# The last two key units of a fused S5, feed-forward and attention kernel, prepared in two parts by heads

### Which function is being tuned?

```python
q, k, v = jnp.split(x_mod @ qkv_w, 3, axis=-1)            # 256 channels each, 16 heads of 16
q = _rms(q, lnq_w)
k = _rms(k, lnk_w)                                        # per head
q, k = _rope(q, k, pos)                                   # q * cos + rot(q) * sin
scores = jnp.einsum('bhqd,bhkd->bhqk', q, k) / jnp.sqrt(Dh)
attn = jax.nn.softmax(scores, axis=-1)
attn_out = jnp.einsum('bhqk,bhkd->bhqd', attn, v)
```

### Which lines change?

Units 3 and 4 are split by heads. The first quad's heads (`LEAD`, 0 to 3) are scaled, turned and split on DVE, transposed by PE and copied by ScalarE. The other twelve are turned on GpSimd, and their parts are made by GpSimd and ScalarE; of these, heads 4 to 7 (`NEXT`) are transposed by PE inside the stream of maxima (two new "stack" entries, ahead of the first maximum of quad 1 over half 1) and copied by DVE, and heads 8 to 15 (`FAR`) by DMA for both units. There are eight early maxima instead of ten, the early part alternates between two banks instead of three, the key matmul of unit 4 is done in two parts (64 and 192 columns), and the value matmul of unit 4 goes to another bank. GpSimd's scaling of the last MLP weight comes after two of its shift steps instead of before.

```diff
-EARLY = 10
+EARLY = 8
...
-WARM_KEYS = (7, 3, 8, 8)
+WARM_KEYS = (7, 3, 5)
...
+        LEAD_STEPS = (8, 17)
...
+        HALVED = (UNITS - 2, UNITS - 1)
+        LEAD, NEXT, FAR, REST_HEADS = range(0, QD), range(QD, 2 * QD), range(2 * QD, NH), range(QD, NH)
...
+                    if MAX_ORDER[i][0] == 1 and MAX_ORDER[i][3] == 1 and MAX_ORDER[i - 1][3] == 0:
+                        blocks[-1] += [("stack", u) for u in HALVED]
...
-            for u in STACKED:
+            for u in (0, OWN_AT):
                 sp.wait_ge(low_done, u + 1)
                 for a in range(OT):
                     nc.sync.dma_start_transpose(stack_of(u, a, slice(0, P), 0, NH), split[:, u % 2, a * NH * P:(a + 1) * NH * P]).then_inc(STACKED[u], 16)
+            for u in HALVED:
+                sp.wait_ge(rest_low, u - HALVED[0] + 1)
+                for a in range(OT):
+                    at = (OT * FAR.start + a * len(FAR)) * P
+                    nc.sync.dma_start_transpose(stack_of(u, a, slice(0, P), FAR.start, NH), split[:, u % 2, at:at + len(FAR) * P]).then_inc(STACKED[u], 16)
 
...
+            def rest_turn(u):
+
+                st = Steps(pool, rest_steps, 6 * HALVED.index(u))
+                if u == UNITS - 1:
+                    pool.wait_ge(rest_scaled, 1)
+                else:
+                    pool.wait_ge(qn_done, u + 1)
+                for heads in (NEXT, FAR):
+                    src, turned_, other = scaled(u, heads), spread(ra, u, heads), spread(rb, u, heads)
+                    st(g.tensor_tensor(out=turned_, in0=src, in1=turn_factors(ropeA, u, heads, 0, DH), op=M))
+                    for lo, hi in ((0, e), (e, 0)):
+                        st(g.tensor_tensor(out=other[:, :, :, lo:lo + e], in0=src[:, :, :, hi:hi + e], in1=turn_factors(ropeB, u, heads, lo, lo + e), op=M))
+                st.wait()
+                g.tensor_tensor(out=groups(ra, u, REST_HEADS), in0=groups(ra, u, REST_HEADS), in1=groups(rb, u, REST_HEADS), op=AD).then_inc(rest_turned, 1)
+
+            def rest_left_over(u):
+
+                pool.wait_ge(rest_high, HALVED.index(u) + 1)
+                g.tensor_tensor(out=groups(r1, u, REST_HEADS), in0=groups(ra, u, REST_HEADS), in1=parts_at(u, REST_HEADS, 1), op=SU).then_inc(rest_left, 1)
+
+            def rest_low_part(u):
+
+                pool.wait_ge(rest_mid, HALVED.index(u) + 1)
+                g.tensor_tensor(out=parts_at(u, REST_HEADS, 2), in0=groups(r1, u, REST_HEADS), in1=parts_at(u, REST_HEADS, 0), op=SU).then_inc(rest_low, 1)
 
             rstd("ff", 3)
...
-            rotate(3)
-            turned_sum(3)
-            first_rest(3)
-            low_part(3)
-            rotate(4)
-
-            pool.wait_ge(low_last, 1)
+
+            pool.wait_ge(lead_steps, LEAD_STEPS[-1])
+            rest_turn(3)
+            rest_turn(4)
+            rest_left_over(3)
+            rest_left_over(4)
+            rest_low_part(3)
+            rest_low_part(4)
...
+            shift_split(1)
+            shift_split(2)
+            all_stacked(pool)
+            g.memset(w_g2[0:REST, MC - 1, :], 0.0).then_inc(pads_set, 1)
+            pool.wait_ge(pads_set, 1)
+            pool.wait_ge(ld_mlp, 16 * 5)
+            gated(w_g2, 3, MC)
+            shift_split(3)
...
+            def lead_parts(u):
+
+                st = Steps(dve, lead_steps, 0 if u == HALVED[0] else LEAD_STEPS[0])
+                e = DH // 2
+                reach(dve, low_done, u - 1)
+                if u == UNITS - 1:
+                    dve.wait_ge(last_rstd, 1)
+                    reach(dve, rope_done, rope_steps_before(u - 1))
+                    st(v.tensor_tensor(out=spread(qn, u, LEAD), in0=lead_keys(), in1=by_head(qrstd, LEAD), op=M))
+                    st.wait()
+                else:
+                    dve.wait_ge(qn_done, u + 1)
+                src, turned_, other = scaled(u, LEAD), spread(ra, u, LEAD), spread(rb, u, LEAD)
+                st(v.tensor_tensor(out=turned_, in0=src, in1=turn_factors(ropeA, u, LEAD, 0, DH), op=M))
+                for lo, hi in ((0, e), (e, 0)):
+                    st(v.tensor_tensor(out=other[:, :, :, lo:lo + e], in0=src[:, :, :, hi:hi + e], in1=turn_factors(ropeB, u, LEAD, lo, lo + e), op=M))
+                st.wait()
...
+                st(v.tensor_copy(parts_at(u, LEAD, high_slots(u)), whole.unsqueeze(2).to_broadcast([P, OT * QD, 3, DH])))
+                st.wait()
+                st(v.tensor_tensor(out=left, in0=whole, in1=parts_at(u, LEAD, 1), op=SU))
+                st.wait()
+                st(v.tensor_copy(parts_at(u, LEAD, mid_slots(u)), left.unsqueeze(2).to_broadcast([P, OT * QD, 2, DH])))
+                st.wait()
+                st(v.tensor_tensor(out=parts_at(u, LEAD, 2), in0=left, in1=parts_at(u, LEAD, 0), op=SU))
+
+            def last_key_sums(heads, step):
 
                 u = UNITS - 1
...
+                st(v.tensor_reduce(out=sums_of(qsum, heads), in_=groups(sq, u, heads), axis=AX.X, op=AD))
+                st.wait()
+                st(v.tensor_scalar(sums_of(qvar, heads), sums_of(qsum, heads), 1.0 / DH, RMS_EPS, M, AD))
+                st.wait()
+                st(v.reciprocal(sums_of(qrstd, heads), sums_of(qvar, heads)))
...
+            def rest_scale():
+
+                u = UNITS - 1
+                dve.wait_ge(last_rstd, 2)
+                v.tensor_tensor(out=spread(qn, u, REST_HEADS), in0=rest_keys(), in1=by_head(qrstd, REST_HEADS),
+                                op=M).then_inc(rest_scaled, 1)
...
-            qk_scale(3)
             ff_residual(3)
             norm_stats("k", 3)
-            qk_turn(3)
+            qk_scale(3)
+            lead_parts(3)
 
...
+            def stack_copy(bank, pos, u):
+
+                v.tensor_copy(key_rows(u, NEXT, slice(0, ST_ROWS)), by_tile(bank[0:ST_ROWS, :].bitcast(BF16))).then_inc(bank_used, 1)
...
-            stream(early[0:4])
-            high_one(3)
-            stream(early[4:6])
-            qk_sums(4)
-            stream(early[6:7])
-            qk_scale(4)
-            qk_turn(4)
-            qk_half_turn(4)
-            split_of_last()
-            stream(early[7:9])
-            stack_in(0)
-            stream(early[9:])
-            stack_in(1)
+            stream(early[0:1])
+            last_key_sums(LEAD, 0)
+            stream(early[1:2])
+            lead_parts(4)
+            stream(early[2:3])
+            last_key_sums(REST_HEADS, 3)
+            stream(early[3:4])
+            rest_scale()
+            stream(early[4:])
...
+            def rest_highs(u):
+
+                act.wait_ge(rest_turned, HALVED.index(u) + 1)
+                if u == HALVED[0]:
                     stacked(act, u - 2)
+                a.activation(parts_at(u, REST_HEADS, high_slots(u)), groups(ra, u, REST_HEADS).unsqueeze(2).to_broadcast([P, OT * len(REST_HEADS), 3, DH]),
+                             ACT.Copy).then_inc(rest_high, 1)
...
+            def rest_mids(u):
+
+                act.wait_ge(rest_left, HALVED.index(u) + 1)
+                a.activation(parts_at(u, REST_HEADS, mid_slots(u)), groups(r1, u, REST_HEADS).unsqueeze(2).to_broadcast([P, OT * len(REST_HEADS), 2, DH]),
+                             ACT.Copy).then_inc(rest_mid, 1)
...
-            other_highs(3)
-            squares(4)
-            mid_part(3)
-            roots(4)
+            lead_squares()
+            last_roots(LEAD, 1)
+            lead_stack(3)
+            rest_squares()
             query_in(1, 0)
             query_in(1, 1)
+            lead_stack(4)
+            last_roots(REST_HEADS, 2)
+            a.activation(warm[:, :], zeros_bf[:, 0:1], ACT.Exp)
             values_in(4)
-            other_highs(4)
-            other_mid(4)
-            stack_in(0)
-            stack_in(1)
-            a.activation(warm[:, :], zeros_bf[:, 0:1], ACT.Exp)
+            rest_highs(3)
+            rest_highs(4)
...
+            def head_rows(u, heads, half):
+
+                sp = split[:, u % 2, OT * P * heads.start:OT * P * heads.stop].rearrange("p (g r) -> p g r", r=P)
+                for i in range(OT * QD):
+                    ins = nc.tensor.transpose(half[:, i * P:(i + 1) * P], sp[:, i, 0:ST_ROWS], ident_bf[:, :])
+                return ins
+
+            def lead_rows(u):
+
+                n = HALVED.index(u)
+                pe.wait_ge(lead_steps, LEAD_STEPS[n])
+                reach(pe, lead_in, n)
+                head_rows(u, LEAD, lead_bank()).then_inc(lead_T, 1)
+
+            def stack_T(bank, u):
+
+                pe.wait_ge(rest_low, HALVED.index(u) + 1)
+                return head_rows(u, NEXT, bank[0:ST_ROWS, :].bitcast(BF16))
...
+                if m == 1 and half == 1:
+                    pe.wait_ge(bank_used, STREAM_AT["stack", UNITS - 1] + 1)
+                if m == 2 and half == 1:
+                    for u in HALVED:
+                        stacked(pe, u)
...
-            stream(early[0:2])
+            query_T(1, 0)
+            query_T(1, 1)
```

(162 more changed lines are left out.)

56 lines of the change are left out of this document (5 added, 51 removed).

### What does the profiler show before the change?

The page is one execution under the profiler, slowest core; times in us unless marked ns, Lnnn a source line. Parts: engine busy times, 40 slices in busy tenths (PEclk is TensorE's granted clock), DMA queues, the critical chain, the costliest instruction groups (busy, mean ns, idle before and its releaser), DMA issues.

```text
span 209.0 us, 3766 instructions; the slowest of 8 cores (206.8 to 209.0 us)
## 1 busy us (share of the span) xinstructions
PE 191.9 (92%) x1378; PEld 135.5 (65%) x1378; DVE 158.9 (76%) x368; ACT 116.0 (56%) x195; POOL 77.1 (37%) x113
## 2 busy tenths in 40 slices
PE   8997989798899998999799899798999999999994
PEld 2456677677799697689767565344455455644993
DVE  3989989778848598979898889899989968216222
ACT  6055963448518717662796675435675778754120
POOL 5128101668999758325752853106000000001000
PEclk9999999999999999999999999999999999999999
DMA  5999997100000000037009019290000000000001
GB/s 95 269 328 233 258 331 194 66 0 0 2 3 2 0 0 3 0 63 141 0 0 187 17 28 176 43 348 26 1 0 3 1 3 1 3 0 2 3 0 50
DMA packets 19586, 15.04 MB, mean 72 GB/s; under 512 B 13488, under 2 KB 17008, under 8 KB 19568
## 3 DMA queue, kind: packets, MB, share of 16 engines
q1 hardware_dynamic: 19568, 14.80, 27.8%
HBM read 11.38 MB, written 0.26 MB: 56 GB/s over the span
## 4 chain that ended last, share of the span: by engine, by line
PE 44%; DVE 33%; issue 9%; POOL 7%; ACT 4%; DMA 1%; POOLq 0%; SPq 0%; DVEq 0%; ACTq 0%
DVE pmax L1262 7%; PE P L2025 6%; PE P L1718 5%; PE P L2012 5%; PE P L1970 4%; PE P L1800 3%; POOL nrm L606 3%; PE P L1812 3%; PE P L1772 3%; PE P L2155 2%; DVE h_lo L1069 2%; DVE bn L847 2%; POOL s_buf L715 2%; PE P L1708 2%; PE P L1829 2%
## 5 line engine op out<-in xcount | busy, mean ns | idle before, releaser
L1262 DVE TENSOR_REDUCE pmax<-P 128x1 f32<-128x512 f32 x64 | 40.3, 681 | 3.4 <-PE P L1970 3.1
L1673 ACT ACTIVATE s_buf<-P 128x1024 f32<-128x1024 f32 x32 | 31.0, 1022 | 13.6 <-PE P L2012 13.6
L1718 PE MATMUL P<-zeros_bf 128*128 128x512 bf16 x97 | 27.3, 416 | 1.2 <-DVE zeros_bf L943 1.0
L1970 PE MATMUL P<-work,q_st 96*128 96x512 bf16 x64 | 20.6, 382 | 3.0 <-DVE pmax L1262 1.2
L1491 ACT ACTIVATE s_buf<-P,small 128x256 f32<-128x256 f32 x32 | 13.4, 470 | 12.6 <-PE P L1785 5.2
L1812 PE MATMUL P<-w_hi,h_hi 128*128 128x256 f32 x64 | 19.2, 300 | 0.0
L1718 PEld LDWEIGHTS P<-zeros_bf 128*128 128x128 bf16 x97 | 10.0, 106 | 13.1 <-issue 4.3
L1812 PE MATMUL P<-w_lo,h_hi 128*128 128x256 f32 x64 | 18.1, 283 | 0.0
L1812 PE MATMUL P<-w_hi,h_lo 128*128 128x256 f32 x64 | 18.1, 283 | 0.0
L1499 ACT ACTIVATE h_hi<-s_buf 128x512 fp32r<-128x512 f32 x16 | 9.8, 628 | 14.8 <-PE P L1812 14.6
L2025 PE MATMUL P<-s_buf,v_all 128*32 128x256 f32 x256 | 17.1, 385 | 0.2 <-ACT s_buf L1673 0.2
(11 more groups left out here) (255 smaller groups left out, 432.0 us busy)
## 6 DMA issues: line engine op xcount, KB each, us to landing
v_all<-in_L_cond_W SPq DMA_DIRECT2D x2, 1024.0 KB, 19.4
work<-in_L_cond_adaln_w SPq DMA_DIRECT2D x1, 1536.0 KB, 24.4
s_buf<-in_L_cond_w_w SPq DMA_DIRECT2D x2, 640.0 KB, 8.2
work<-in_L_cond_Wm SPq DMA_DIRECT2D x1, 768.0 KB, 9.7
w_qkv<-in_L_cond_qkv_w SPq DMA_DIRECT2D x1, 768.0 KB, 15.0
s_buf<-in_L_cond_w_w SPq DMA_DIRECT2D x1, 704.0 KB, 6.2
x_tok<-in_x SPq DMA_DIRECT2D x2, 256.0 KB, 5.5
work<-in_L_cond_Wm SPq DMA_DIRECT2D x1, 512.0 KB, 6.0
```

Source lines behind the costliest of these rows:

```text
L1262: v.tensor_reduce(out=pmax[:, m, hd, t, half:half + 1], in_=bank, axis=AX.X, op=ALU.max).then_inc(bank_used, 1)
L1673: a.activation(probs[:, b % PROBS, :], (P01, P23)[b % 2][:, :], ACT.Exp).then_inc(p_ready, 1)
L1718: mm(bank, zeros_bf[:, :], zeros_bf[:, :].unsqueeze(1).to_broadcast([P, BANK // P, P]), start=True, stop=True)
L1970: return mm(bank, q_st[0:SP_ROWS, h, t * P:(t + 1) * P], k_st[0:SP_ROWS, h, half * BANK:(half + 1) * BANK], start=True, stop=True)
```

### How fast was the old version?

| | before |
|---|---|
| time, median of 3 | 210.67 us |
| the profiled execution's own time | 210.79 us |
| its span | 209.0 us |
| PE busy | 191.9 us (92%) |
| DVE busy | 158.9 us (76%) |
| ACT busy | 116.0 us (56%) |
| POOL busy | 77.1 us (37%) |
| chain that ended last | PE 44%, DVE 33%, issue 9%, POOL 7%, ACT 4% |

### What was expected?

Key preparation was taken to bound until 132 us, then DVE's row maxima, then PE from about 149 us. Terms -0.7 +1.25 +0.6 +0.5 gave 1.65 us slower, taken as 1.4: 212.1 us, range 209.2 to 213.6.

### Faster or slower?

The edit cost 3.1% of the run time.

The kernel with the change took 217.35 us (216.98 to 217.86, 4 runs), the kernel before in the same session 210.82 us (210.52 to 210.99). The ratio is 1.0313 with a 95% interval of 1.0287 to 1.0339: 6.5 us slower. Their median is 213.9 us for the changed kernel (32 values, first session) and 208.2 us for the kernel before (36 values, later session); the eight cores of the profiled execution of the kernel before have a median of 208.0 us.

The account below looks back on a forecast made before the run.

Parts of the forecast that it names:

- PE's wait for the stack copies: Inside the stage, PE waits for the second copy before issuing the next maximum, emptying the three-bank queue once: about 0.6 us.
- The preparation of the keys: Before the stage: first maximum of the stage near 131.8 us instead of 132.49, 0.7 us won.
- The sizes of the small DVE operations: Before the stage: about eleven small DVE operations per unit, estimated at 0.25 to 0.3 us each.
- The key matmul of 64 columns: First quad's key matmuls before the stage: weight loads already took 1.59 us, so lead keys come hardly earlier, near 120.8 us.
- The stack copies in the run of maxima: Two 98x1024 copies move from the preparation's end into the maxima, where DVE sets the pace: about 1.25 us added.
- The two maxima that fall later: Inside the stage: two formerly early maxima fall into the stretch that PE bounds, 0.5 us added.
- The strongest way to the other side: Small DVE operations nearer 0.2 us, stage starting near 130 us, 2.5 us earlier, copies hidden behind PE: about 209.3 us.

### Why was the prediction wrong?

The direction was right, slower, but the size was not: 212.1 us was forecast with 209.2 to 213.6, and 217.35 us was measured. The forecast sum was 1.65 us (taken as 1.4), the measured loss 6.5. The step that failed is the price of PE's wait for the stack copies: it was put at 0.6 us, or 1.85 us with the copies, and the two together cost 3.0 us at full clock and 5.3 us with the fallen clock behind them.

The main cause of the measured outcome is the place of the two stack entries (PE's transposes of the last keys of heads 4 to 7, and DVE's copies of them) in the stream of row maxima, each of which is a PE matmul and a DVE reduction. They stand directly before the first maximum that needs them, between the scores of the first and the second pair of blocks. PE must drain its banks to transpose into them and then stands until DVE has copied both, and the scores of the next pair are behind that wait. ScalarE's exponentials waited 4.9 us there on the slowest core. The second pair of blocks started 6.1 us behind the first instead of 3.05 on a core whose clock stayed up: 3.0 us. On the slowest core and five others the granted clock then also fell to the 1.2 GHz level, where eight score matmuls took 1.71 us instead of 0.88, another 2.3 us. With the two entries alone moved ahead of the first scores, the same copies and transposes took the kernel to 213.9 us, and the first to the third pair of blocks took 6.05 us again. With matmuls on zeros in the waits instead, the clock stayed up, the 3.0 us stayed, and the kernel took 215.2 us. With the stack entries moved and two GpSimd operations put later, which is the second cause below, the cores that could be compared had a median span of 209.2 us, against 207.95 for the kernel before beside them. What is left lies inside the attention, where the first to the last pair of blocks took 44.5 to 44.8 us on two cores instead of 42.9, and no run won it back.

Point by point:

- The preparation of the keys was forecast to end 0.7 us earlier. It ended more than that earlier: DVE began the first maximum behind the preparation near 130.2 us instead of 132.49, and the maxima of heads 0 to 3 (quad 0) were done 1.5 us earlier on the slowest core and 2.2 us on a core whose clock did not fall near 129 us. The sizes of the small DVE operations were right (0.29 us). The key matmul of 64 columns was not: I held it to the 1.59 us of weight loads of the 256-column pass, and it took 1.10 us, with 0.97 us of loads.
- That this gain reaches the scores was taken for granted, and this step failed. DVE's two operations on eight columns took 0.80 and 1.18 us instead of 0.17 each, because GpSimd's scaling of a weight and its bias sum, which now fall on the same moment, held them. With these two operations of GpSimd alone put behind the shift, both took 0.17 us again, and the median span of the cores fell from 213.9 to 212.8 us. The Trainium skill says in SBUF — State Buffer, section "Who interferes with whom", that VectorE and GpSimd share a pair of ports that one instruction takes whole while the other blocks. The trace agrees: each of the two ended within 0.03 us of a GpSimd operation's end, while the row maxima, which that section says never contend on this chip, stayed at about 0.62 us beside a GpSimd that was busy 3.9 of 4 us.
- The stack copies in the run of maxima were put at 1.25 us. This was about right: moved ahead of the scores they cost 1.4 us.
- PE's wait for the second copy was put at 0.6 us of emptied queue, as a loss of DVE's. This is the term that failed most: it was DVE's gap that I counted, and not that PE's list is in order and the next scores are behind the wait, so that PE stood twice and ScalarE with it. The copies and this wait together were put at 1.85 us, and cost 3.0 us at full clock and 5.3 us with the clock's part.
- The granted clock was read as 1.0 all through the trace of before and left out of the sum. The forecast had no term for what a longer wait of PE does to it. The Trainium skill says in TensorE: Matmul & The Clock Gate, section "What's actually happening", that the clock is granted at one of two levels by how busy PE has been. The trace agrees: it fell behind PE's waits near 129 and 143 us, and it stayed up near 143 us with the waits filled. The fall near 129 us cost about 1 us with what hung on it: the one core that it spared had its first exponentials 26.35 us after the last feed-forward residual, the seven others 27.4 to 27.6. No run filled the waits ahead of that fall.
- The two maxima that fall later were put at 0.5 us of PE. The losses at the starts of quads 1 and 2 (the second and third group of four heads) and behind the tenth pair of blocks were 1.65 us in all. Ten early maxima, with the stacks and GpSimd's operations moved too, brought the first to the last pair from 44.8 to 42.8 us on one core and from 44.5 to 44.0 on another, and cost 0.8 to 1.2 us ahead of the first; the median span was 209.5 us with ten and 209.2 with eight. Sending the shifts of quads 1 and 2 two maxima earlier alone won nothing (217.97 us).

The strongest way to the other side was a stage that starts 2.5 us earlier while the copies hide behind PE. The first half came (about 2.5 us at PE's first maximum of the stage), but on the slowest core none of it was left at the first exponentials; the second half did not.

### What carries over to other kernels?

A wait in an in-order engine costs what is queued behind it and not the gap it makes in the engine that it waits for: before a transpose with a copy is moved into a stream, look at which instruction follows it on PE, and give the stream other entries between the copy and its first reader. When a stage is moved earlier, list what GpSimd and VectorE do at the new moment, as a short operation in the chain can be held by a long one beside it (here 1.18 us instead of 0.17). And new waits of PE, here of 1.19 and 0.35 us close together, can take the granted clock down on some cores, so in a kernel that lives at 1.0 they should be counted with what comes behind them or filled.

### What did the runs show of the hardware?

The clock fell here without a single long wait. Between the first scores and the fall near 143 us, the longest waits of PE on the slowest core were 1.19 us, up to 141.75, and 0.35 us, up to 142.92. The kernel before had 0.16 and 0.81 us at that place, and its clock stayed at 1.00. Cores with the same instructions differed: in one profiled execution cores 2 and 5 kept 1.00 through 142 to 150 us and six others fell, and core 7 alone kept it through 128 to 134 us. From the first to the last pair of blocks the two cores that kept the clock near 143 us took 47.4 and 47.6 us and the six others 49.2 to 50.0, and the spans of one execution lie 4.2 us apart (211.9 to 216.1 us) where those of the kernel before were 2.2 us apart.
